# Row sums of one block per chunk on GpSimd instead of VectorE, in a two-layer graph kernel

**Profiler page.** How to read it: one execution, slowest core, us unless ns; L and a number is a source line. 1 busy time by engine, 2 the same in 40 slices (tenths; PEclk the granted TensorE clock), 3 DMA queues, 4 the chain that set the end, 5 groups by cost and what they waited for, 6 DMA issues and landing times.

```text
span 940.8 us, 8959 instructions
## 1 busy us (share of the span) xinstructions
PE 892.4 (95%) x3266; PEld 591.7 (63%) x3266; DVE 716.8 (76%) x672; ACT 387.9 (41%) x567; POOL 219.5 (23%) x210
## 2 busy tenths in 40 slices
PE   6999999999999879998989999999999999999994
PEld 2545665777777657776767677777777544444442
DVE  6799999999989959997699999999999801111212
ACT  4322133242443557775644545454544103222222
POOL 2100000020110000000010311311302267777773
PEclk9999999999999999999999999999999999999997
DMA  9876656554636777888000222323232679999982
GB/s 331 312 280 236 267 216 253 219 185 179 224 140 220 307 272 270 310 316 286 24 1 0 56 66 58 73 63 66 57 68 56 192 260 354 335 334 370 347 314 61
DMA packets 44396, 187.70 MB, mean 200 GB/s; under 512 B 5568, under 2 KB 14656, under 8 KB 25408
## 3 DMA queue, kind: packets, MB, share of 16 engines
q1 hardware_dynamic: 34240, 174.08, 52.9%
q0 software_dynamic: 4736, 10.49, 3.6%
q10 hardware_dynamic: 5376, 2.56, 0.9%
HBM read 182.91 MB, written 4.19 MB: 199 GB/s over the span
## 4 chain that ended last, share of the span: by engine, by line
DVE 32%; DVEq 22%; POOL 15%; PE 12%; issue 12%; ACT 5%; DMA 1%; ACTq 0%; POOLq 0%
POOL gathered L1104 13%; DVEq L978 12%; DVE acc L772 8%; DVE top L977 7%; DVE idx L979 7%; PE psum L346 4%; DVEq L982 4%; DVE a_lo L778 4%; DVEq L765 3%; ACT a_hi L590 3%; PE psum L367 2%; PE psum L358 2%; PE psum L360 2%; PE psum L384 1%; POOL pow_out L1054 1%
## 5 line engine op out<-in xcount | busy, mean ns | idle before, releaser
L661 ACT ACTIVATE rows<-psum,neg_sq 128x1024 f32<-128x1024 f32 x128 | 142.2, 1117 | 146.5 <-PE psum L462 79.4
L590 ACT ACTIVATE a_hi<-ring 128x2048 fp32r<-128x2048 f32 x64 | 122.1, 1913 | 131.6 <-PE psum L367 72.5
L346 PE MATMUL psum<-ring,feat_c 128*128 128x512 f32 x384 | 167.3, 592 | 0.0
L778 DVE TENSOR_TENSOR a_lo<-ring,a_hi 128x2048 fp32r<-128x2048 f32 x64 | 146.0, 2286 | 11.6 <-ACT a_hi L590 11.3
L977 DVE MAX8 top<-rows 128x8 f32<-128x4096 f32 x32 | 141.3, 4417 | 7.7 <-ACT rows L661 6.3
L979 DVE FIND_INDEX8 idx<-top,rows 128x8 uint32<-128x4096 f32 x32 | 141.4, 4419 | 0.0
L772 DVE TENSOR_TENSOR acc<-acc,ring 128x2048 f32<-128x2048 f32 x56 | 131.2, 2343 | 5.2
L1104 POOL DMA_INDIRECT gathered<-scaled_features,idx_now x128 | 123.9, 968 | 43.9 <-issue 37.6
L346 PE MATMUL psum<-ring,feat_a 128*128 128x512 f32 x288 | 129.0, 600 | 0.0
L346 PEld LDWEIGHTS psum<-ring,feat_c 128*128 128x128 f32 x384 | 72.0, 190 | 86.1 <-issue 85.8
L358 PE MATMUL psum<-a_hi,feat_b_hi 128*128 128x512 f32 x256 | 104.4, 408 | 4.5 <-ACT a_hi L590 2.3
(11 more groups left out here) (110 smaller groups left out, 966.2 us busy)
## 6 DMA issues: line engine op xcount, KB each, us to landing
ring<-in_at SPq DMA_DIRECT2D x148, 1024.0 KB, 5.0
early_tiles<-in_at SPq DMA_DIRECT2D x32, 512.0 KB, 5.0
x_sb<-in_x SPq DMA_DIRECT2D x8, 256.0 KB, 8.3
scaled_features<-feat_c POOLq DMA_DIRECT2D x8, 256.0 KB, 2.8
gathered<-scaled_features,idx_now POOLq DMA_INDIRECT x128, 5.3
out<-out_sb ACTq DMA_DIRECT2D x8, 256.0 KB, 4.7
b_row<-in_b ACTq DMA_DIRECT2D x3, 64.0 KB, 9.7
w<-in_w ACTq DMA_DIRECT2D x2, 64.0 KB, 10.0
```

What stands on the lines that cost most here:

```text
L346: last = nc.tensor.matmul(psum[:, bank, :], feat[:, s * K + k, :], slot(n)[:, k, :], start=(first and k == 0), stop=(final and k == K - 1))
L590: nc.scalar.activation(a_parts2[0][:, m % 2], slot(n), ACT.Copy).then_inc(hi_ready, 1)
L661: nc.scalar.activation(rows[:, t % 2, q * 2 * CHUNK:(q + 1) * 2 * CHUNK], psum[:, BANK_PAIRS + 2 * (at % 2):BANK_PAIRS + 2 * (at % 2) + 2, ...
L778: return nc.vector.tensor_tensor(a_parts2[1][:, m % 2], slot(n), a_parts2[0][:, m % 2].bitcast(F32), ALU.subtract)
```

**Starting point.**

| what | value |
|---|---|
| time, median of 3 runs | 943.36 us (942.71 to 943.73) |
| profiled execution, its own time | 942.59 us |
| profiled execution, span | 940.8 us |
| granted TensorE clock, mean | 0.99 |
| PE busy | 892.4 us, 95% |
| DVE (VectorE) busy | 716.8 us, 76% |
| ACT (ScalarE) busy | 387.9 us, 41% |
| POOL (GpSimd) busy | 219.5 us, 23% |

**Reference program.**

```python
h = relu(layernorm(x))
a = alpha[0]; A1 = a * adj, with (1 - a) added on its diagonal
x = x + relu((inv_deg[:, None] * A1 @ h) @ W.T + b)       # inv_deg = 1 / A1.sum(axis=1)
h = relu(layernorm(x))
d = 1 / sqrt(adj.sum(axis=1))
z = leaky_relu((d[:, None] * (adj @ (d[:, None] * h))) @ W1 + b1)
S = exp(-distance(z_i, z_j) / 2), kept for the 4 nearest of each row, 0 elsewhere
A2 = S + adj; d2 = 1 / sqrt(A2.sum(axis=1))
out = x + (d2[:, None] * (A2 @ (d2[:, None] * h))) @ W2 + b2
```

**Modification.** For chunks r = 1 to 5, block number 2 of the chunk (a plain one) is no longer added into `acc` by VectorE. GpSimd adds its four parts of 512 columns: two adds into `norm` and `z_sq_t`, tiles that are otherwise used only in the second sweep, and one that joins them. VectorE adds that result when it folds, which takes one instruction of 128x512 more. The slot's next load waits for GpSimd's sum and no longer for VectorE. In GpSimd's program the block's sum stands before the power of the chunk.

```diff
+POOL_BLOCK = 2
...
+    by_pool = {r: r * GROUPS + POOL_BLOCK for r in range(1, CHUNKS - POOL_BLOCK)}
+    pooled = {n: r for r, n in by_pool.items()}
...
                     if before >= THIRD_AT or (before < SECOND_AT and not twice[before]):
                         sp.wait_ge(pe_blocks, before + 1)
-                    if before < THIRD_AT:
+                    if before in pooled:
+                        sp.wait_ge(pool_sums, pooled[before])
+                    elif before < THIRD_AT:
                         sp.wait_ge(dve_blocks, before + 1)
...
             def row_sums(n):
+                if n in pooled:
+                    dve.sem_inc(dve_blocks, 1)
+                    return
                 dve.drain()
...
-            def fold_sums():
+            def fold_sums(r):
                 dve.drain()
                 nc.vector.tensor_tensor(acc[:, 0:2, :], acc[:, 0:2, :], acc[:, 2:4, :], ALU.add)
                 dve.drain()
-                nc.vector.tensor_tensor(deg_part[:, :], acc[:, 0, :], acc[:, 1, :], ALU.add)
+                if r in by_pool:
+                    nc.vector.tensor_tensor(acc[:, 0, :], acc[:, 0, :], acc[:, 1, :], ALU.add)
+                    dve.drain()
+                    dve.wait_ge(pool_sums, r)
+                    nc.vector.tensor_tensor(deg_part[:, :], acc[:, 0, :], norm[:, :, :].rearrange("p k f -> p (k f)"),
+                                            ALU.add).then_inc(pool_added, 1)
+                else:
+                    nc.vector.tensor_tensor(deg_part[:, :], acc[:, 0, :], acc[:, 1, :], ALU.add)
...
+            def block_sums(r):
+                n = by_pool[r]
+                pool.wait_ge(pool_added, r - 1)
+                arrived(pool, n)
+                parts = (norm[:, :, :].rearrange("p k f -> p (k f)"), z_sq_t[:, :])
+                for part, into in enumerate(parts):
+                    nc.gpsimd.tensor_tensor(into, slot(n)[:, 2 * part, :], slot(n)[:, 2 * part + 1, :], ALU.add)
+                pool.drain()
+                nc.gpsimd.tensor_tensor(parts[0], parts[0], parts[1], ALU.add).then_inc(pool_sums, 1)
+
             for c in range(CHUNKS):
+                if c + 1 in by_pool:
+                    block_sums(c + 1)
                 powers(c)
                 if c < CHUNKS - 1:
                     place_fa(c)
```

More of the change, by code:

```diff
@@ L196, in graph_layers @@
         part_kept = sem("part_kept")
+        pool_sums = sem("pool_sums")
+        pool_added = sem("pool_added")
         nbias_ready = sem("nbias_ready")
@@ L855, in _ @@
                     biases(j + SLOTS - 1)
-            fold_sums()
+            fold_sums(0)
             dve.wait_ge(small_in["b"], DMA)
@@ L894, in _ @@
                         finish1_d(r - 1)
-                fold_sums()
+                fold_sums(r)
             def product2(k):
```

**Outcome.** The edit cost 1.1% of the run time.

The changed kernel takes 952.51 us (950.95 to 956.37) against 943.04 us before: a ratio of 1.0106, interval 1.0075 to 1.0137. Its span is 950.5 us, 9.7 us more.

A forecast was written before the change was run, and what follows sets the result against it. The prediction took the chain of waits to run through VectorE, with TensorE almost abreast. It expected 1.5 us back of TensorE's 4 and 0.9 where the sweeps meet: 943.4 - 2.4 = 941.0 us, range 937.5 to 944.0.

The forecast's parts named there:

- That contention exists: Chunks 1 to 5, first sweep: GpSimd's three adds hold up VectorE, costing it about 1.3 us per chunk.
- the netting: VectorE per chunk: row sum 2.29 us less fold 0.69, net 1.6, less 1.3 hold-up; 1.4 to 5 us in all.
- The asymmetry of the bound: Chunks 1 to 5: a lighter VectorE gives back only TensorE's idle times, some 4 us and 10.0 where the sweeps meet.
- contention twice as dear: Two-input adds cost VectorE 2.6 us per chunk; it loses 5 us, half hidden, 946 us; slower 0.17.

**Why the prediction was wrong.**

**The main cause.** GpSimd's adds hold VectorE up, in the stretch where TensorE lives on VectorE's results. The changed kernel takes 9.5 us more (952.51 us against 943.04). Its VectorE is busy 717.6 us; by instructions (five row sums of 2.29 us less, five folds of 0.69 us more, from 716.8) it should be 708.8 us, so 8.8 us, 1.8 us per chunk, are hold-up. With the adds left out of the changed kernel the time was 942.15 us, 1.0003 of the kernel before; with the adds put alone beside the kernel before it was 953.86 us, 1.0134.

**That contention exists** was forecast, from one row sum of 2.73 us behind a cast, and the price was of the right order: 1.3 us of hold-up per chunk forecast, 1.8 measured. That it came so near is partly luck. The prediction took the cast beside that row sum for 1.18 us long, the mean of its group; the cast itself took 0.61 us, in the timeline before:

```profile
57.11 0.61 POOL L1060 CAST fa_hi<-fa_now 128x512 fp32r<-128x512 f32 x1 [1.45 <-DVE fa_lo_a L847]
```

The hold-up is mutual. GpSimd's second add starts at 76.63 us while VectorE's copy runs until 77.75 and ends at 78.87, 1.1 us after the copy; the row sum that starts at 77.84 ends at 81.02, 2.29 us, its full undisturbed length, after 78.73. Each seems to wait until the other is done. The Trainium skill, SBUF — State Buffer, "SBUF: two separate sides", states such a rule: "The shared pair is an exclusive lock, not a bandwidth split", for GpSimd against VectorE instructions with two SBUF inputs or in a two-port mode. The trace agrees: in chunk 2 of the changed kernel VectorE's first copy is held up by 0.45 us (1.68 in place of 1.23), the row sum by 0.89 (3.18 in place of 2.29), a copy of 128x4 by 0.30 (0.47 in place of 0.17) and GpSimd's second and third add by 0.97 and 1.87 (2.24 and 3.13 in place of 1.27 and 1.26), each 0.14 to 0.15 us less than what the other engine's instruction still had to run at that moment.

**The step that failed is the netting: the value of what was removed, set against the hold-up.** The prediction counted the row sum at its 2.29 us, less 0.69 us for the fold, and so had 8.0 us of VectorE's time in five chunks to pay 6.5 us of hold-up from. But the row sum stood where VectorE otherwise waits for GpSimd's power: that wait is 1.54 to 1.76 us per chunk in the changed kernel, in chunk 2 from 87.36 to 89.12 us. With the row sums removed and nothing put in their place, VectorE was busy 10.7 us less, waited 8.6 us more for the power, and the kernel was only 2.6 us faster (939.86 against 942.43 us). The additional fold costs about 2.3 us, as the difference of two runs with and without it (942.15 and 939.86 us). So removal and fold together are worth nothing that can be told from noise (0.3 us), and not 8.0, and the adds are left: -2.6 + 2.3 + 11.4 = 11.1 us from the parts run singly, 9.5 us measured. With this one term put right, the prediction's own 6.5 us of hold-up would have had nothing to be paid from; that the price was higher (8.8 us of VectorE's time) did the rest.

**The asymmetry of the bound.** The prediction said that a lighter VectorE can give back only TensorE's idle time, some 4 us. The 2.6 us that came back lie within that. For time added to VectorE there is no such bound. The prediction priced a net loss only for contention twice as dear, and let half of that loss be hidden (946 us), which was too low as well. Adding nothing but GpSimd adds to the kernel before gave 7.1, 11.4 and 15.3 us of loss, as medians, for 6.8, 9.6 and 12.4 us of VectorE's hold-up; the profiled executions, in which the hold-up was read, took 6.4, 9.9 and 13.0 us more than the profiled one before. TensorE and VectorE run so closely abreast that lost time goes through in full.

**In chunk 3 TensorE's clock adds to the loss.** In the changed kernel the step that needs the power comes 12.75 us behind the chunk's product with `wt`, which TensorE does once per chunk (111.14 to 123.89), 10.47 us before the change (109.97 to 120.44). TensorE's wait for the chunk's first split block (its upper part, from ScalarE) grows by the same 2.3 us, from 1.16 to 3.45 us, in its timeline after:

```profile
129.81 0.77 PE L367 MATMUL psum<-a_hi,fa_hi 128*128 128x512 f32 x1 [3.45 <-ACT a_hi L599]
```

and behind that wait the granted clock is half (1.2 GHz) for the next 5 us, in the window (granted clock third from the end):

```profile
130.00:135.00 5.00, 5.00 (x12) 3.91 (x13) 4.91 (x4) 1.47 (x1) 0.00 (x0) 0.50 0.84 351
```

Before, behind the wait of 1.16 us, it stayed at 1.00. Five microseconds at half the clock are 2.5 us of work; with the longer wait that makes about the 4.9 us by which chunk 3 became longer (36.26 to 41.12 us from its product with `wt` to that of the next chunk).

**What the wait for the power cost.** Drawing the next step ahead of it in the changed kernel gave 948.79 us (1.0069 of the kernel before, against 1.0106; the intervals overlap). The wait isn't the cause: the kernel without the adds has the same waits (10.1 us in six times) and loses nothing. It is why the removal bought so little.

**What stays open.** The adds of the block itself cost 11.4 us, adds of a constant tile at the same place 7.1 us. VectorE's hold-up differs too (9.6 and 6.8 us), so nothing has to be put down to the slot and its loads; that they take no part at all was not shown. Nor did any run let GpSimd start earlier: in the changed kernel its first add in chunk 2 waits 17.42 us for VectorE's fold of the chunk before, which still reads `norm`. Whether a second buffer, and adds spread over other work, would cost less is not tested; ahead of the power and behind it, the two places tried, they cost 7.1 and 15.3 us.

**What to carry to other kernels.**

Before work is moved to GpSimd, look at what VectorE does at that moment: three adds that took 1.3 us each undisturbed cost VectorE 1.8 us per chunk here, against 2.29 us for the moved row sum, and the partial result had to be folded in on top. Ask of an instruction that is to go what wait it fills; a row sum in front of a step that waits for another engine is worth its length less that wait: here 2.29 less 1.75 us, 2.7 us in five chunks, where 2.6 us were measured. Where two engines run abreast as here, count time taken off as bounded by the other's idle time, and time put on as going through in full.

**What the runs showed of the hardware that was not expected.**

- Small VectorE instructions of one input are held up by GpSimd's adds too: a copy of 128x4 took 0.47 in place of 0.17 us, and a comparison of 128x4 in chunk 1 (L820) 1.14 in place of 0.17 us.
- Beside row sums without gaps each of the ten GpSimd adds of 128x512 from a constant tile took 3.08 to 3.09 us, undisturbed 1.04 us with the same operands. Undisturbed, the same shape with two different inputs took GpSimd 1.27 us and VectorE 0.69 us, 1.8 times as long. The Trainium skill, GPSIMD Engine Reference, "Engine selection", gives about twice for operations with two inputs. The trace comes near it (1.8) where the adds ran undisturbed, and not where both engines ran (3.13 us for the third add of chunks 2 to 5, 4.5 times VectorE's 0.69 us).
- One wait of TensorE of 3.45 us was followed by some 5 us at half clock (1.2 GHz granted), one of 1.16 us was not.
